# V's combinations for the seven-product stage on one engine, with the casts of ScalarE one slice ahead

### What is the reference?

```python
def _L0_cond_ref(x, A, B, adapter_ids):          # RANK 16, scaling 1
    Bx = jnp.einsum('bni,bri->bnr', x, B[adapter_ids])
    return jnp.einsum('bnr,bor->bno', Bx, A[adapter_ids])
def _L1_cond_ref(x, weight, bias, scale, wq, wscale, wzp, bq, bscale, bzp):
    dW = jnp.einsum('i,ijk->jk', scale * wscale, wq.astype(f32)) + jnp.dot(scale, wzp.astype(f32))
    db = jnp.einsum('i,ij->j', scale * bscale, bq.astype(f32)) + jnp.dot(scale, bzp.astype(f32))
    return jnp.einsum('bsi,oi->bso', x, weight + dW) + bias + db
x = x + _L0_cond_ref(x, L0_cond_A, L0_cond_B, itok_B_4_50)      # x (8, 512, 2048) f32
x = x + _L1_cond_ref(x, L1_cond_weight, L1_cond_bias, condB_scale, itok_Bx4096x4096_0_255,
                     condB_wscale, _lenS, itok_Bx4096_0_255, condB_bscale, _lenS)
```

### What does the change do?

VectorE makes combination 2 as well, in the three steps that GpSimd had, and its low part last in the slice; `t_three` of GpSimd is gone, so that a slice has fourteen VectorE operations (before ten, and four of GpSimd). ScalarE issues the casts of slice `t + 1` ahead of emptying the accumulator of tile `t`; before, it was the casts of slice `t` and then the accumulator of tile `t`.

```diff
-        tb_step, tb_pool, tb_hi = map(sem, ("tb_step", "tb_pool", "tb_hi"))
+        tb_step, tb_hi = map(sem, ("tb_step", "tb_hi"))
-        TB_DVE, TB_POOL = 10, 4
+        TB_STEPS = 14
-            def t_three(k):
-                f3 = xf[:, 3]
-                if k == 0:
-                    pool.wait_ge(tile_done, p4.n0 + 1)
-                pool.tensor_tensor(f3, b_part(0, 1, 1, k), b_part(0, 0, 1, k), ALU.subtract).then_inc(tb_pool, 1)
-                pool.wait_ge(tb_pool, TB_POOL * k + 1)
-                pool.tensor_tensor(f3, f3, b_part(1, 1, 1, k), ALU.add).then_inc(tb_pool, 1)
-                pool.wait_ge(tb_pool, TB_POOL * k + 2)
-                pool.tensor_tensor(f3, f3, b_part(1, 0, 1, k), ALU.subtract).then_inc(tb_pool, 1)
-                pool.wait_ge(tb_hi, 4 * k + 4)
-                pool.tensor_tensor(t_parts_v[:, 2, 1, k], f3, t_parts_v[:, 2, 0, k], ALU.subtract).then_inc(tb_pool, 1)
...
-                    t_three(t)
                     store_tile(out_v[j, :, cols], n + t, t % 2, cols)
...
             def batch_again(ph, it):
+                t_his(0)
                 for t in range(ph.tiles):
-                    t_his(t)
+                    if t + 1 < ph.tiles:
+                        t_his(t + 1)
                     tile_out(ph, it, t)
             def t_his(k):
-                for n, (which, f, ready, at) in enumerate(((0, 0, tb_step, TB_DVE * k + 3),
-                                                           (1, 1, tb_step, TB_DVE * k + 5),
-                                                           (3, 2, tb_step, TB_DVE * k + 7),
-                                                           (2, 3, tb_pool, TB_POOL * k + 3))):
+                for n, (which, f, ready, at) in enumerate(((0, 0, tb_step, TB_STEPS * k + 3),
+                                                           (1, 1, tb_step, TB_STEPS * k + 5),
+                                                           (3, 2, tb_step, TB_STEPS * k + 7),
+                                                           (2, 3, tb_step, TB_STEPS * k + 10))):
...
             def t_build(k):
-                f0, f1, f2 = [xf[:, n] for n in range(3)]
+                f0, f1, f2, f3 = [xf[:, n] for n in range(4)]
...
                 dve.tensor_tensor(f2, f2, f1, ALU.subtract).then_inc(tb_step, 1)
-                for n, which in enumerate((0, 1, 3)):
+                dve.tensor_tensor(f3, b_part(0, 1, 1, k), b_part(0, 0, 1, k), ALU.subtract).then_inc(tb_step, 1)
+                dve.wait_ge(tb_step, at(8))
+                dve.tensor_tensor(f3, f3, b_part(1, 1, 1, k), ALU.add).then_inc(tb_step, 1)
+                dve.wait_ge(tb_step, at(9))
+                dve.tensor_tensor(f3, f3, b_part(1, 0, 1, k), ALU.subtract).then_inc(tb_step, 1)
+                dve.wait_ge(tb_step, at(10))
+                for n, which in enumerate((0, 1, 3, 2)):
                     dve.wait_ge(tb_hi, 4 * k + n + 1)
-                    if n == 2:
-                        dve.wait_ge(tb_step, at(7))
...
-            dve.wait_ge(tb_pool, TB_POOL * KB // 2)
             prep_s1(0)
...
-            pe.wait_ge(tb_step, TB_DVE * KB // 2)
-            pe.wait_ge(tb_pool, TB_POOL * KB // 2)
+            pe.wait_ge(tb_step, TB_STEPS * KB // 2)
             pe.wait_ge(acc_free, P4_END + ACC_BANKS)
```

More of the change, by code:

```diff
@@ L1153, in t_build @@
             def t_build(k):
-                f0, f1, f2 = [xf[:, n] for n in range(3)]
+                f0, f1, f2, f3 = [xf[:, n] for n in range(4)]
                 def at(n):
-                    return TB_DVE * k + n
+                    return TB_STEPS * k + n
                 if k == 0:
@@ L1171, in t_build @@
                 dve.tensor_tensor(f2, f2, f1, ALU.subtract).then_inc(tb_step, 1)
-                for n, which in enumerate((0, 1, 3)):
+                dve.tensor_tensor(f3, b_part(0, 1, 1, k), b_part(0, 0, 1, k), ALU.subtract).then_inc(tb_step, 1)
[5 more added lines that the diff above has]
+                for n, which in enumerate((0, 1, 3, 2)):
                     dve.wait_ge(tb_hi, 4 * k + n + 1)
-                    if n == 2:
-                        dve.wait_ge(tb_step, at(7))
                     dve.tensor_tensor(t_parts_v[:, which, 1, k], xf[:, n], t_parts_v[:, which, 0, k],
                                       ALU.subtract).then_inc(tb_step, 1)
-                dve.wait_ge(tb_step, at(TB_DVE))
+                dve.wait_ge(tb_step, at(TB_STEPS))
             for k in range(KB // 2):
```

### What does the profiler show before the change?

The page is one execution under the profiler, slowest core; times in us unless marked ns, Lnnn a source line. Parts: engine busy times, 40 slices in busy tenths (PEclk is TensorE's granted clock), DMA queues, the critical chain, the costliest instruction groups (busy, mean ns, idle before and its releaser), DMA issues.

```text
span 1653.0 us, 23987 instructions
## 1 busy us (share of the span) xinstructions
PE 1491.7 (90%) x8946; PEld 841.1 (51%) x8946; DVE 988.4 (60%) x1546; ACT 530.0 (32%) x832; POOL 425.8 (26%) x571
## 2 busy tenths in 40 slices
PE   0346888999999999999999999989999999999996
PEld 0335777886555554545455554434444444444442
DVE  2797687714666765666422123999666566666650
ACT  1564422322544344434423231222222222222220
POOL 2033463542111111121101113761212121222211
PEclk9968999999999999999999999999999999999998
DMA  8887788865788776887432323312222222222210
GB/s 254 287 324 267 281 305 314 298 244 217 251 314 306 286 273 238 315 292 276 143 125 103 131 104 108 127 38 81 93 87 83 90 83 78 83 97 98 95 64 26
DMA packets 91413, 300.84 MB, mean 182 GB/s; under 512 B 19657, under 2 KB 23195, under 8 KB 80192
## 3 DMA queue, kind: packets, MB, share of 16 engines
q1 hardware_dynamic: 60272, 188.00, 33.4%
q10 hardware_dynamic: 14768, 70.13, 11.4%
q0 software_dynamic: 16288, 41.55, 7.1%
HBM read 226.05 MB, written 73.18 MB: 181 GB/s over the span
## 4 chain that ended last, share of the span: by engine, by line
PE 57%; DMA 14%; DVE 13%; issue 6%; ACT 4%; DVEq 2%; POOL 1%; ACTq 1%; POOLq 0%; SPq 0%
PE tr L1447 18%; PE acc L1374 14%; PE acc L1447 13%; DMA wq_sb<-in_wq 11%; PE acc L1358 4%; DVE v_nat L963 3%; PE tr L1273 3%; PE g_ps L1291 2%; ACT xf L659 2%; DVEq L932 1%; DMA x_nat<-in_x 1%; DVE xf L1164 1%; DVE half L963 1%; DMA half<-in_lora_a 1%; PE tr L1453 1%
## 5 line engine op out<-in xcount | busy, mean ns | idle before, releaser
L1374 PE MATMUL acc<-vt,xt 128*128 128x512 f16 x2304 | 524.4, 380 | 0.0
L1374 PEld LDWEIGHTS acc<-vt,xt 128*128 128x128 f16 x2304 | 223.4, 98 | 235.4 <-issue 1.2
L963 DVE SCALAR_TENSOR_TENSOR v_nat<-wq_sb,coef,v_nat 128x1024 f32<-128x1024 int32 x192 | 243.9, 1298 | 55.9 <-DMA wq_sb<-in_wq 53.5
L492 POOL TENSOR_TENSOR out_sb<-out_sb,v_inv 128x512 f32<-128x512 f32 (+1 forms) x88 | 100.9, 1146 | 583.3 <-ACT out_sb L724 583.2
L623 POOL TENSOR_TENSOR xt<-xt,v_inv 128x512 f32<-128x512 f32 x56 | 70.7, 1263 | 398.9 <-ACT xt L883 398.3
L1447 PE MATMUL tr<-vt,wq_sb 128*128 128x512 f16 x672 | 152.3, 384 | 8.1 <-POOL vt L597 8.1
L1447 PE MATMUL acc<-half,wq_sb 128*128 128x512 f16 x672 | 149.6, 379 | 0.0
L943 DVE TENSOR_TENSOR xt<-tr,xt 128x512 f16<-128x512 f32 x104 | 68.6, 686 | 119.1 <-ACT xt L666 118.9
L1358 PE MATMUL acc<-vt,half 128*128 128x256 f16 x1152 | 129.3, 273 | 1.4 <-ACT out_sb L724 1.4
L1358 PEld LDWEIGHTS acc<-vt,half 128*128 128x128 f16 x1152 | 112.0, 98 | 15.6 <-ACT out_sb L724 2.2
L724 ACT ACTIVATE out_sb<-acc,x_sc 128x512 f32<-128x512 f32 (+1 forms) x80 | 47.9, 600 | 219.2 <-PE acc L1379 132.8
(11 more groups left out here) (194 smaller groups left out, 1895.7 us busy)
## 6 DMA issues: line engine op xcount, KB each, us to landing
wq_sb<-in_wq SPq DMA_DIRECT2D x256, 512.0 KB, 6.4
x_nat<-in_x ACTq DMA_DIRECT2D x29, 1024.0 KB, 7.8
xt_parts<-xt ACTq DMA_DIRECT2D x26, 1024.0 KB
wq_sb<-xt_parts SPq DMA_DIRECT2D x42, 512.0 KB, 4.1
out<-out_sb POOLq DMA_DIRECT2D x56, 256.0 KB, 2.8
out<-xt POOLq DMA_DIRECT2D x56, 256.0 KB, 2.9
v_nat<-in_weight SPq DMA_DIRECT2D x12, 1024.0 KB, 4.9
v_nat<-xt_parts SPq DMA_DIRECT2D x14, 512.0 KB, 4.0
```

The source lines that it names most:

```text
L492: pool.tensor_tensor(own, own, v_inv[:, cols], ALU.mult).then_inc(out_ready, 1)
L963: dve.scalar_tensor_tensor(dst, wq_sb[:, n % WQ_SLOTS, :], coef[:, 0, a:a + 1], dst, ALU.mult, ALU.add).then_inc(wq_used, 1)
L1374: pe.matmul(bank[:], xt[:, slot, px, k, :], vt[half][:, pv, k, col:col + TILE], start=(k == 0 and s == 0), stop=False)
```

### How long did it take before?

| what | before |
|---|---|
| median of 3 runs (range) | 1660.6 us (1656.08 to 1664.29) |
| the profiled execution, its span | 1654.52 us, 1653.0 us |
| TensorE busy | 1491.7 us, 90% of the span |
| VectorE busy | 988.4 us, 60% |
| ScalarE busy | 530.0 us, 32% |
| GpSimd busy | 425.8 us, 26% |

### What was predicted before the run?

The build of V's combinations was taken to be slower than the matmuls beside it; a 7.3 us earlier start and 2.75 us of clock make 10 us, less half a microsecond: 1660.6 - 9.6 = 1651 us, range 1645 to 1657.

### What happened to the run time?

Faster: a run takes 0.59% less time than it did.

The kernel after takes 1650.97 us (median of 7 runs, 1642.66 to 1656.68) against 1659.33 us of the kernel before on the same chips (7 runs, 1656.08 to 1664.29). The ratio is 0.9941 with a 95% interval of 0.9915 to 0.9966: faster by 0.6%, between 0.3 and 0.9%. The two medians alone are 8.36 us apart, 0.5%.

What follows compares the result with a forecast made beforehand.

Steps and rivals of the forecast that it cites:

- VectorE's operations are slow because GpSimd works beside them: In the build of V's combinations, the same VectorE operation takes 0.69 us alone and 1.52 us beside GpSimd.
- Eight slices take 80 to 84 us, with the multiply left to GpSimd stretching most of them by 0.8 us: In the build, fourteen VectorE operations make 9.7 us a slice, plus 0.8 us in most; the build ends between 1100 and 1105.
- TensorE starts the products 7.3 us earlier, held by ScalarE's emptying of the last accumulator: Before the seven products, ScalarE's 0.67 us emptying ends last, so TensorE starts at about 1105.8, 7.3 us earlier.
- The pause halves the clock, which costs 2.75 us: Behind TensorE's 8.08 us pause, 5.50 us run at clock 0.50, costing 2.75 us; the new pause is too short for that.
- Casting one slice ahead of emptying the accumulators keeps ScalarE's wait for them out of the build: In the build's slices, casting ahead was to keep ScalarE's wait for the accumulators out of the chain; no size given.
- Half a microsecond off, for a build that may run over: Half a microsecond taken off the 10 us gain, for a build that may run a little over.
- The products behind are bound by TensorE, with the first sums of x ready in time, so the whole gain reaches the end: In the seven products, TensorE bounds and first sums of x are ready, so the whole gain reaches the end: 9.6 us.
- The other side: VectorE's operations stay slow without GpSimd's four, fourteen at 1.52 us each: In the build, 21.3 us a slice, eight ending at 1191, the kernel about 1738 us; chance of slower 0.04.

### Why was the prediction right, and where a step of it was not?

The prediction was 1651 us, 0.6% faster; measured were 1650.97 us and a ratio of 0.9941 (0.9915 to 0.9966). The main cause is the one that it named: GpSimd's operations had slowed VectorE's. V's combinations for the seven products are built in eight slices, beside the matmuls of the stage called `p4`. With four of GpSimd's five operations a slice given to VectorE, a slice took 10.36 instead of 11.45 us, the build ended 1.7 us before `p4`'s last matmul instead of 8 us behind it, and TensorE's pause ahead of the seven products fell from 8.08 to 0.82 us. The stretch from the start of the build to the first product became 7.25 us shorter, and the products, no longer begun at a halved clock, 2.72 us: together 9.97 us.

That the median came within 0.03 us of the forecast is chance. The forecast took 9.6 us off 1660.6 us, the median of three runs, where seven runs gave 1659.33 us, and the seven runs of the kernel after lie 14 us apart. Point by point:

- *VectorE's operations are slow because GpSimd works beside them.* Right, and the main cause of the gain. Three operations of 128x512 that did not change took 1.42 to 1.92 us on the mean in the trace before, with GpSimd beside them, and 0.69 to 0.80 us in the trace after. When GpSimd's four operations were put back beside the new build on data of their own, a slice grew from 10.38 to 14.36 us, 1.00 us for each; the one slice of that run in which GpSimd made none took 10.38 us. The slice's sum closes on that: 11.45 us before, less 4 x 1.00 for the operations taken from GpSimd, plus 4 x 0.69 for those given to VectorE, is 10.2 us; 10.36 us were measured. The Trainium skill's page "SBUF — State Buffer" states, in section "Who interferes with whom", that a VectorE instruction with two inputs in SBUF contends with a GpSimd instruction that reads SBUF, and, in section "Summary: rules for kernel authors", that whichever issues second then blocks until the first is done. The trace agrees: with the four put back, the two engines' operations end in turn, GpSimd's 1.02 us behind VectorE's and VectorE's 0.54 to 0.55 us behind GpSimd's.

- *Eight slices take 80 to 84 us, with the multiply left to GpSimd stretching most of them by 0.8 us.* Right: they took 82.89 us, and the last four operations of a slice took 3.46 us beside that multiply and 2.50 us without it, 0.96 us more.

- *TensorE starts the products 7.3 us earlier, held by ScalarE's emptying of the last accumulator.* Right: the stretch from the start of the build to the first product fell from 92.68 to 85.43 us, 7.25 us, and ScalarE's emptying, 0.69 us, ends 0.10 us before the first product. The eight slices gain 8 x 1.1 us, but `p4`'s own matmuls end the stretch now, 1.7 us behind the build, so a faster build brings nothing more: with ScalarE's old order put back the build took 0.63 us less, and the pause was 0.82 us again.

- *The pause halves the clock, which costs 2.75 us.* Right in size: the granted clock was 0.50 for 5.50 us behind a pause of 8.08 us and 1.00 throughout behind one of 0.82 us, and the stretch of the products became 2.72 us shorter. It is a cost of its own: with the kernel before and TensorE kept at work through most of the pause by 30 matmuls whose result nothing reads, the build took as long as before, the clock stayed at 1.00 and the products became 2.09 us shorter. The rest, 0.6 us, went there into the second product's wait for VectorE's first sum of x, which in the kernel after begins 2.5 us ahead of the products. The Trainium skill's page "TensorE: Matmul & The Clock Gate", section "What's actually happening", names 1.2 GHz as the clock of an idle array and 2.4 GHz as that of a busy one; the trace agrees on the two levels, with 0.50 for the first 5.50 us behind the pause and 1.00 beyond them.

- *Casting one slice ahead of emptying the accumulators keeps ScalarE's wait for them out of the build.* This step failed: there was nothing to keep out. With the combinations moved to VectorE and ScalarE's old order left as it was, the kernel took 1650.57 us, ratio 0.9941 (0.9913 to 0.997), and both the stretch up to the first product and that of the products equalled those of the kernel after to 0.01 us. VectorE's slices, at 10.25 to 10.39 us there, still fit beside `p4`'s tiles of 10.58 us. And with the order changed and GpSimd keeping its operations, made a slice ahead too, the slice stayed at 11.46 us, and the two stretches together became 2.1 us shorter instead of 10.

- *Half a microsecond off, for a build that may run over.* Not needed: the build ended 1.7 us before `p4`'s last matmul. The traces give 9.97 us where the prediction took 9.6.

- *The products behind are bound by TensorE, with the first sums of x ready in time, so the whole gain reaches the end.* Right: TensorE is busy for 523.13 of 523.14 us there.

- *The other side: VectorE's operations stay slow without GpSimd's four, fourteen at 1.52 us each.* It did not come; 0.69 us was the price where GpSimd was quiet.

### What carries over to other kernels?

Work given to GpSimd is not free while VectorE is the engine to wait for: here each GpSimd operation of 128x512 took 1.00 us from VectorE, more than the 0.69 us that VectorE needs to do the operation itself, and the loss stands in the trace as VectorE's busy time, seen only by setting the same operation with and without a neighbour side by side. Where a pause of TensorE goes, look at the granted clock behind it, but also at the next input in line: the clock's 2.72 us came back whole where VectorE's next sum was begun 2.5 us ahead of the products, and only 2.09 us of them where it began with the products. And where the stages ahead of a change vary by 12 us from one trace to the next, a change of 10 us is read from the stretch it acts on, not from the span of one execution.

### What did the runs show of the hardware that was not expected?

A short pause need not cost the clock: behind pauses of 0.82, 1.59 and 1.81 us, each in another kernel, the granted clock of the next product was 1.00. In the kernel with GpSimd's four operations put back it fell inside `p4` (the stage ahead of the products) too: three times TensorE waited 3.54 to 3.57 us there for an accumulator, the granted clock of the 3.3 to 3.6 us behind was 0.50 to 0.61, and the next 48 matmuls took 12.22, 13.28 and 12.22 us, while behind waits of 0.95 to 2.02 us they took 10.52 us. GpSimd pays too when the two run side by side: its f32 operations in that kernel take 1.48 to 1.50 us beside VectorE's, and 1.15 to 1.16 us after VectorE has stopped.
